# A DLRM tower with the pairs of three batch tiles taken through DRAM and twelve fields looked up by one-hot products

### Which function is being tuned?

```python
def reference(r_dense_features, ids, tbl_0, ..., tbl_25, W_top1, b_top1, W_top2, b_top2, W_top3):
    e = jnp.stack([tbl_0[ids[:, 0]], ..., tbl_25[ids[:, 25]]], axis=1)     # 512 x 26 x 128
    sd = jnp.einsum('bfd,bd->bf', e, r_dense_features)
    ss = jnp.einsum('bfd,bgd->bfg', e, e)
    iu, ju = jnp.triu_indices(26, k=1)
    z = jnp.concatenate([r_dense_features, sd, ss[:, iu, ju]], axis=1)     # 128 + 26 + 325
    h = jnp.concatenate([z, r_dense_features], axis=1)                     # 607 wide
    h = jnp.maximum(h @ W_top1 + b_top1, 0.0)                              # 512 wide
    h = jnp.maximum(h @ W_top2 + b_top2, 0.0)                              # 256 wide
    return h @ W_top3
```

### Which lines change?

PICKED goes from 11 to 12: a twelfth field is looked up by one-hot products, and 56 gathers are left. For the first three tiles the gram is no longer turned on TensorE: SyncE stores it to DRAM, laid out with the samples innermost, and eight rectangular loads (boxes) bring the pairs back with the pairs on the partitions. The order of the pairs inside the chunks is changed for that, and the rows of W_top1 are loaded in 26 pieces in the same order, behind the last table. The last tile still turns its pairs on TensorE. The gram has two buffers, the order of the work on TensorE is written out by hand, and some PSUM banks change their use.

```diff
-    PICKED = 11
+    PICKED = 12
...
-    slot_lots = [[0, 1, 2], [10, 11, 12, 13], [14, 15, 16, 17], [3, 4, 5], [7, 8]]
+    slot_lots = [[0, 1], [10, 11, 12, 13], [14, 15, 16, 17], [3, 4, 5], [7, 8]]
...
+    boxes = [(0, 4, 0, 0), (20, 2, 0, 104), (22, 2, 0, 116), (24, 2, 0, 124), (4, 4, 1, 0), (16, 4, 1, 88),
+             (8, 4, 2, 0), (12, 4, 2, 72)]
+    column_place = {c0 + i: P * chunk + p0 + i * (COLUMNS - c0) for c0, n, chunk, p0 in boxes for i in range(n)}
+    column_length = {c0 + i: COLUMNS - c0 for c0, n, chunk, p0 in boxes for i in range(n)}
+    assert sorted(column_place) == list(range(COLUMNS)) and sum(column_length.values()) == P * CHUNKS
+    weight_row = [PAIRS0 + sum(COLUMNS - k for k in range(c)) for c in range(COLUMNS)]
...
-    lots_after_lookup = {1: (0, 0), 2: (0, 1), 3: (0, 2), 5: (0, 3), 6: (0, 4), 7: (1, 0), 8: (1, 1), 9: (1, 2)}
-    lots_in_step = {
-        0: {"batches": [(1, 3)], "pairs": [(1, 4)]},
-        1: {"half": [(2, 0)], "products": [(2, 1), (2, 2)], "batches": [(2, 3)], "pairs": [(2, 4)]},
-        2: {"half": [(3, 0)], "products": [(3, 1), (3, 2)], "batches": [(3, 3)], "pairs": [(3, 4)]},
-        3: {},
-    }
-    assert LOTS == 5 and TILES == 4 and PICKED == 11
+    even_batches, odd_batches = [2, 4, 0, 6], [3, 1, 5]
+    chunk_needs = {2: (1, 1), 1: (2, 2), 0: (4, 3)}
+
+    lots_after_lookup = {1: (0, 0), 2: (0, 1), 3: (0, 2), 5: (0, 3), 6: (0, 4), 7: (1, 0), 8: (1, 1), 9: (1, 2), 10: (1, 3)}
+    assert LOTS == 5 and TILES == 4 and PICKED == 12
...
+        gram_store = [nc.dram_tensor(f"gram_store{t}", [QUADRANT, COLUMNS, P], F32, kind="Internal").ap()
+                      for t in range(LAST)]
...
-        gram = sb("gram", [P, COLUMNS, QUADS])
-        pairs = sb("pairs", [QUADS, GROUPS, PAIRS])
-        pairs_t = sb("pairs_t", [P, CHUNKS, P])
+        gram = sb("gram", [P, 2, COLUMNS, QUADS])
+        pairs = sb("pairs", [QUADS, GROUPS, CHUNKS * P])
+        pairs_t = sb("pairs_t", [P, TILES, CHUNKS, P])
...
-                if x == 5:
+                if x == 9:
                     for c, row in enumerate([0, DENSE1]):
                         sp.dma_start(w1_dense2[:, c, :], w_top1[row:row + D, :]).then_inc(w1_dense_loaded, 16)
-                if x == 6:
-                    sp.dma_start(w2[:], w_top2.rearrange("(c p) n -> p c n", p=P)).then_inc(w2_loaded, 16)
-                if x in (8, 9, 10):
-                    c = x - 8
-                    for p0, p1 in even_parts(chunk_rows[c]):
-                        row = PAIRS0 + P * c
-                        sp.dma_start(w1_pairs[p0:p1, c, :],
-                                     w_top1[row + p0:row + p1, :]).then_inc(w1_pairs_loaded, 16)
+            for c in range(COLUMNS):
+                n, row, (chunk, p0) = column_length[c], weight_row[c], divmod(column_place[c], P)
+                sp.dma_start(w1_pairs[p0:p0 + n, chunk, :], w_top1[row:row + n, :]).then_inc(w1_pairs_loaded, 16)
+            sp.dma_start(w2[:], w_top2.rearrange("(c p) n -> p c n", p=P)).then_inc(w2_loaded, 16)
+
+            for tile in range(LAST):
+                sp.wait_ge(product0_kept, tile + 1)
+                sp.wait_ge(product1_kept, tile + 1)
+                for j in range(GROUPS):
+                    sp.dma_start(gram_store[tile][:, :, QUADS * j:QUADS * (j + 1)],
+                                 gram[QUADRANT * j:QUADRANT * (j + 1), tile % 2, :, :]).then_inc(gram_stored[tile], 16)
+                sp.wait_ge(gram_stored[tile], 16 * GROUPS)
+                for c0, n, chunk, p0 in boxes:
+                    length, line = COLUMNS - c0, COLUMNS * P
+                    source = bass.AP(tensor=gram_store[tile].tensor, offset=(c0 + 1) * line + c0 * P,
+                                     ap=[[line + P, n], [line, length], [1, P]])
+                    sp.dma_start(pairs_t[p0:p0 + n * length, tile, chunk, :], source).then_inc(pairs_loaded[tile], 16)
...
+                    else:
+                        pe.wait_ge(product0_kept, tile)
+                elif tile:
+                    pe.wait_ge(product1_kept, tile)
...
-            for tile in range(LAST):
-                multiply(tile, 0)
-                if tile:
-                    layer2(tile - 1, range(M1))
-                else:
-                    look_up_rest(4, CELLS)
-                turn_lots_at(tile, "half")
-                multiply(tile, 1)
-                turn_lots_at(tile, "products")
-                layer1_dense(tile, range(0, 2))
-                turn_batches(tile, 0)
-                turn_batches(tile, 1)
-                layer1_dense(tile, range(2, M1))
-                turn_lots_at(tile, "batches")
-                turn_pairs(tile, 0)
-                turn_lots_at(tile, "pairs")
-                turn_pairs(tile, 1)
-                layer1_pairs(tile, 0)
-                turn_pairs(tile, 2)
-                layer1_pairs(tile, 1)
-                layer1_pairs(tile, 2)
+            multiply(0, 0)
+            look_up_rest(4, CELLS)
+            multiply(0, 1)
+            turn_lot(1, 4)
+            multiply(1, 0)
+            layer1_dense(0, range(M1))
+            turn_lot(2, 0)
+            multiply(1, 1)
+            turn_lot(2, 1)
+            turn_lot(2, 2)
+            layer1_dense(1, range(M1))
+            turn_lot(2, 3)
+            turn_lot(2, 4)
+            multiply(2, 0)
+            for c in range(CHUNKS):
+                layer1_pairs(0, c, c == CHUNKS - 1)
+            multiply(2, 1)
+            turn_lot(3, 0)
+            layer2(0, range(M1))
+            turn_lot(3, 1)
+            for c in range(CHUNKS):
+                layer1_pairs(1, c, c == CHUNKS - 1)
+            layer1_dense(2, range(M1))
+            turn_lot(3, 2)
+            layer2(1, range(M1))
+            turn_lot(3, 3)
+            for c in range(CHUNKS):
+                layer1_pairs(2, c, c == CHUNKS - 1)
+            turn_lot(3, 4)
 
             multiply(LAST, 0)
+            layer2(2, range(M1))
+            multiply(LAST, 1)
             layer1_dense(LAST, range(0, 2))
-            multiply(LAST, 1)
+            turn_batches(0)
+            turn_batches(1)
             layer1_dense(LAST, range(2, M1))
-            turn_batches(LAST, 0)
-            turn_batches(LAST, 1)
-            layer2(LAST - 1, range(M1))
-            turn_pairs(LAST, 0)
+            turn_pairs(2)
+            turn_pairs(1)
+            layer1_pairs(LAST, 2, False)
+            layer1_pairs(LAST, 1, False)
+            turn_pairs(0)
             layer3(0)
-            turn_pairs(LAST, 1)
+            layer1_pairs(LAST, 0, True)
             layer3(1)
-            layer1_pairs(LAST, 0)
-            turn_pairs(LAST, 2)
-            layer1_pairs(LAST, 1)
-            layer1_pairs(LAST, 2)
             layer2(LAST, range(M1))
-            layer3(LAST - 1)
+            layer3(2)
             layer3(LAST)
...
+            def keep_product0(tile):
                 dve.wait_ge(product_made, 2 * tile + 1)
-                if tile:
-                    dve.wait_ge(quads_turned, 2 * tile)
-                keep_product(nc.vector.tensor_copy, 0).then_inc(product0_kept, 1)
...
+            keep_product0(0)
+            keep_product0(1)
+            keep_even_lot(2, 0)
+            keep_even_lot(2, 2)
+            keep_even_lot(2, 4)
+            keep_product0(2)
+            keep_even_lot(3, 1)
+            keep_even_lot(3, 3)
+            keep_product0(LAST)
+
+            dve.wait_ge(quads_turned, 1)
+            dve.wait_ge(pairs_zeroed, 1)
+            keep_batch(nc.vector.tensor_copy, 2).then_inc(quads_even_kept, 1)
+            keep_batch(nc.vector.tensor_copy, 4).then_inc(quads_even_kept, 1)
+            keep_pairs(2, 0)
+            keep_batch(nc.vector.tensor_copy, 0).then_inc(quads_even_kept, 1)
+            keep_batch(nc.vector.tensor_copy, 6).then_inc(quads_even_kept, 1)
+            keep_pairs(0, 2)
...
+            keep_product1(0)
+            keep_odd_lot(1, 4)
+            keep_product1(1)
+            keep_odd_lot(2, 1)
+            keep_odd_lot(2, 3)
+            act.wait_ge(columns_ready, 1)
+            keep_h1(0)
+            keep_product1(2)
+            keep_odd_lot(3, 0)
+            keep_h2(0)
+            keep_h1(1)
+            keep_odd_lot(3, 2)
+            keep_h2(1)
+            keep_odd_lot(3, 4)
+            keep_h1(2)
+            keep_h2(2)
+            keep_product1(LAST)
+
+            act.wait_ge(quads_turned, 2)
+            act.wait_ge(pairs_zeroed, 1)
+            keep_batch(nc.scalar.copy, 3).then_inc(quads_odd_kept, 1)
+            keep_batch(nc.scalar.copy, 1).then_inc(quads_odd_kept, 1)
+            keep_batch(nc.scalar.copy, 5).then_inc(quads_odd_kept, 1)
+            act.wait_ge(pairs_turned, 2)
+            nc.scalar.copy(pairs_t[:, LAST, 1, :], pairs_ps[1]).then_inc(pairs_kept[1], 1)
+            keep_h1(LAST)
```

### What did one profiled run look like?

The page is one execution under the profiler, slowest core; times in us unless marked ns, Lnnn a source line. Parts: engine busy times, 40 slices in busy tenths (PEclk is TensorE's granted clock), DMA queues, the critical chain, the costliest instruction groups (busy, mean ns, idle before and its releaser), DMA issues.

```text
span 153.0 us, 3759 instructions
## 1 busy us (share of the span) xinstructions
PE 107.5 (70%) x1591; PEld 90.3 (59%) x1591; DVE 66.5 (43%) x172; ACT 72.7 (48%) x149; POOL 69.0 (45%) x66
## 2 busy tenths in 40 slices
PE   5999995999898942111110103989968999997994
PEld 4788774887776830010000003979957988886993
DVE  3997997998969500000000000264227215612521
ACT  3899999999999910000000000063427335523610
POOL 4788887987778777777777720000000000000000
PEclk9999999999999997555555555599999999999999
DMA  4997999999961212222221210000000000000000
GB/s 129 250 222 217 250 270 237 281 235 247 220 168 36 56 51 51 55 56 57 56 51 51 51 34 0 4 4 0 4 4 0 4 4 4 4 4 4 0 2 1
DMA packets 6946, 12.92 MB, mean 84 GB/s; under 512 B 1945, under 2 KB 3988, under 8 KB 6930
## 3 DMA queue, kind: packets, MB, share of 16 engines
q1 hardware_dynamic: 5010, 8.76, 23.5%
q0 software_dynamic: 1920, 3.94, 10.5%
HBM read 12.68 MB, written 0.01 MB: 83 GB/s over the span
## 4 chain that ended last, share of the span: by engine, by line
PE 40%; issue 34%; ACT 19%; DMA 4%; SPq 1%; DVE 0%
PE product L408 10%; ACT distance L701 7%; PE sums L465 7%; ACT high L690 5%; PE quad L329 5%; PE sums L480 5%; DMA table<-in_tbl 4%; PE turned L390 3%; PE quad L425 2%; PE product L441 2%; ACT one_hot L705 2%; ACT pairs L244 2%; PE sums L452 2%; ACT feat L234 1%; PE sums L441 1%
## 5 line engine op out<-in xcount | busy, mean ns | idle before, releaser
L309 POOL DMA_INDIRECT rows<-in_tbl,index x60 | 68.4, 1141 | 19.2 <-issue 18.0
L408 PE MATMUL product<-feat 128*27 128x27 f32 x1024 | 16.6, 200 | 36.0 <-issue 36.0
L408 PEld LDWEIGHTS product<-feat 128*27 128x27 f32 x1024 | 13.2, 111 | 39.7 <-issue 39.0
L329 PE MATMUL quad<-one_hot,high 125*128 125x512 f32 (+1 forms) x96 | 27.0, 404 | 1.2 <-issue 0.8
L600 DVE TENSOR_SCALAR one_hot<-id_wide,row_number 125x512 fp32r<-125x512 f16 x65 | 27.2, 484 | 1.4 <-ACT id_wide L682 1.4
L239 ACT COPY gram<-product 128x416 f32<-128x416 f32 x4 | 2.0, 505 | 50.4 <-PE product L408 50.4
L329 PE MATMUL quad<-one_hot,low 125*128 125x512 f32 (+1 forms) x96 | 24.0, 378 | 0.0
L329 PEld LDWEIGHTS quad<-one_hot,high 125*128 125x128 f32 x96 | 17.6, 200 | 5.9 <-issue 2.3
L618 DVE COPY feat<-quad 128x256 f32<-128x256 f32 x1 | 0.6, 644 | 46.1 <-PE quad L329 46.1
L329 PEld LDWEIGHTS quad<-one_hot,low 125*128 125x128 f32 x96 | 18.1, 194 | 3.3
L244 DVE COPY pairs<-quad 32x104 f32<-32x104 f32 (+13 forms) x56 | 11.8, 210 | 9.0 <-PE quad L425 8.2
(11 more groups left out here) (55 smaller groups left out, 89.4 us busy)
## 6 DMA issues: line engine op xcount, KB each, us to landing
table<-in_tbl SPq DMA_DIRECT2D x11, 448.0 KB
rows<-in_tbl,index POOLq DMA_INDIRECT x60
id_wide<-id_spread SPq DMA_DIRECT2D x8, 112.0 KB
table<-in_tbl SPq DMA_DIRECT2D x11, 52.0 KB
w_dense<-in_W_top SPq DMA_DIRECT2D x2, 256.0 KB
w<-in_W_top SPq DMA_DIRECT2D x1, 512.0 KB
w_pairs<-in_W_top SPq DMA_DIRECT2D x2, 256.0 KB
rows<-in_r_dense_features SPq DMA_DIRECT2D x1, 256.0 KB
```

The source lines that it names most:

```text
L309: nc.gpsimd.indirect_dma_start(out=rows[:, tile, r, :], out_offset=None, in_=tables[f], in_offset=bass.IndirectOffsetOnAxis(ap=index[:, ti ...
L329: return pe.matmul(looked_up[(x + (h or 0)) % 2][:, b], part[:, x % 2, D * c:D * (c + 1)], one_hot[:, x % 2, c, b], start=(n == 0 and c == ...
L408: mm = pe.matmul(product[bank][QUADRANT * j:QUADRANT * j + SLOTS, q, 0:SLOTS], f, f, start=True, stop=True)
```

### What were the times without the change?

| | before |
|---|---|
| time, median of 3 runs | 155.95 us (153.01 to 156.98) |
| profiled execution, its own time | 154.84 us |
| its span | 153.0 us |
| TensorE matmul busy | 107.5 us (70%) |
| VectorE / ScalarE / GpSimd busy | 66.5 / 72.7 / 69.0 us |
| chain that ended last | TensorE 40%, issue 34%, ScalarE 19%, DMA 4% |

### What was expected?

Gathers were taken to hold back the products, then TensorE to set the pace. 153.0 less 5 (gathers), 4 to 5 net (pairs), 1 (last stage) was put near 144 span, about 147 timed; predicted 147.5 us, range 141 to 157.

### Did it help?

Run time went down by 1.5%.

| | before | changed |
|---|---|---|
| time, median of 10 runs each | 154.7 us (153.01 to 156.98) | 153.05 us (150.66 to 156.03) |
| ratio, 95% interval | | 0.9847 (0.9776 to 0.9918) |
| profiled execution, its own time | 154.84 us | 153.47 us |
| its span | 153.0 us | 151.6 us |

The change makes the kernel faster by 1.5%, 0.8 to 2.2% by the interval. I had forecast 147.5 us.

What follows compares the result with a forecast made beforehand.

Steps and rivals of the forecast that it cites:

- The end of the gathers frees the products: Ahead of the products on TensorE: four gathers fewer, about 1.25 us apiece, bring full rate 5 us earlier, near 89.7.
- The twelfth lookup fits into the idle stretch: Ahead of the products on TensorE: the added lookup is more work there but fits into the idle time; no size given.
- 12 us leave TensorE for three tiles: Turning of the pairs on TensorE: 3.3 us plus about 1 us more, 4 us a tile, 12 us in all, go away.
- That last stage: Last tile, which keeps its way, 18.3 us from 134.67 to the end: the sum takes 1 us off as shorter.
- A trip of 11 us that gives half of it back: Pairs through DRAM: about 11 us a trip, one behind another, third landing near 124, half of the 12 us given back.
- the sum: Whole kernel: 153.0 less 5, less some 4 to 5 net, less 1: span near 144, about 147 us timed.
- The strongest way to the other side: Trips through DRAM: small stores cost twice as much, 17 us a trip, third landing near 142, 165 us; slower overall 0.18.

### Why was the prediction wrong: the trips through DRAM saved half of what I forecast and cost nearly twice?

The main cause of the outcome: the products of the gram came forward by 6.2 us, some 4 of them by the four gathers fewer, and the way of the pairs through DRAM, a trip of one store in four parts and eight loads per tile, took 4.8 back. These trips saved 6.4 us of TensorE's time and cost 11.2: SyncE issues twelve DMAs per tile at 0.6 to 0.7 us each, TensorE waits for the pairs, 7.1 us in all, and then does part of its sums at a lower clock. As changed the kernel took 153.05 us, where the kernel before took 154.7. With the trips left out it took 141.66 us (one run). With four of a tile's eight loads issued by GpSimd it took 148.2, where the kernel before took 153.73, and the stage from the first products at full rate to the end fell from 63.0 to 57.9 us: that SyncE's issue of the loads is part of the cost is shown. How the rest of the cost divides between the issue of the stores, the landings and the start of the first trip is not.

- **The end of the gathers frees the products: right in mechanism.** I forecast full rate 5 us earlier, near 89.7; it came 6.2 earlier, at 88.57. With 15 gathers left out of the kernel before, it began at 74.23 us in place of 94.76. With twelve fields in the kernel before and nothing else changed, it began at 90.81, 4.0 earlier, and the time was 152.27 us against 154.68. With the trips in both kernels, it began at 92.88 with 60 gathers and at 88.57 with 56, 4.3 earlier. One profile can't price this to the microsecond: with 56 gathers the last one ended between 83.3 and 86.7 us in five profiles, with 60 at 87.7 and 89.3 in two. (The row of the gathers, 68.4 us busy and 19.2 of gaps for 60, gives 1.46 us apiece and not the 1.25 that I took from it; the trace has one every 1.25 us.)
- **The twelfth lookup fits into the idle stretch: right.** With twelve fields in the kernel before, the lookup was added ahead of the products, and they still reached full rate 4.0 us earlier.
- **12 us leave TensorE for three tiles: too large, near twice.** I took the 3.3 us between the transposes of the gram and the first sums, and 1 us more, as time that goes away. In that window TensorE also did matmuls of the dense part of layer 1 (L452) and turned gathered blocks of the next tile (L390), work that stays; its timeline in the kernel before is below this item. With the trips left out the stage behind the products took 51.8 us in place of 58.2: 6.4 us, the kept last tile's new order included. That last stage, for which I took off 1 us, takes 17.8 us from 133.79 to the end, 0.5 less than the 18.3 before.

```profile
115.42 0.61 PE L452 MATMUL sums<-dense_t,w_dense 128*128 128x128 f32 x4
115.87 0.49 PE L390 MATMUL turned<-ident,rows 128*128 128x128 f32 x3
...
117.02 0.44 PE L390 MATMUL turned<-ident,rows 128*128 128x128 f32 x2
```

- **A trip of 11 us that gives half of it back: this is the step that failed.** The length came out, by luck: the three trips took 33.5 us from the first issue (94.86) to the last landing (128.32), 11.2 each. But I had made it of 3328 pieces at 32 ns, a price taken from the 512-byte rows of the gathers, 6.7 us, and of the ends of two transfers, for which I had no row. The pieces took 12.8 ns, 2.7 us on 16 engines, so they were the cheap part. What I left out was the issue: four stores and eight loads one after another on SyncE, some 8 us of each trip. I also had the trips start too early. The third landing near 124 puts the first issue at 91, 1.3 us behind the full rate at 89.7; it came 6.3 us behind it, after the rest of the first tile's products, the last lookup and the copies. So the third tile's sums began at 128.37 us, where they began at 117.77 with the trips left out. The trips cost 11.2 us (63.0 - 51.8), where I gave back half of 12, and more than the 6.4 that they save: a loss of 4.8 where I had a gain of 4 to 5. With the trips but eleven fields the kernel took 158.0 us against 154.68.
- **That a wait costs more than its length was not in the sum.** Behind the last wait the sums of a tile took 4.47 us in place of 2.84, with a granted clock of 0.72 of full speed in that stretch. Waits of 7.1 us and 3.1 us of slower sums (4.34, 2.94 and 4.47 us for the three tiles, against 2.94, 2.84 and 2.84 without trips) make up 10.2 of the 11.2 us.
- **The sum did not add up.** Half of 12 us is 6, not 4 to 5, and 153.0 less 5, less 4 to 5, less 1 is 142 to 143, not 144. With the measured terms it is 153.0 - 6.2 - 6.4 + 11.2 = 151.6 us.
- **The strongest way to the other side** was small stores at twice the cost and 165 us. Nothing of the kind happened in the changed kernel. It came about, by another cause, where the four stores were made one and half of the loads were issued by GpSimd: the one store left the end marks of 4 DMA engines, where each of the four left 16, it landed after 12.0 us in place of 6.05, and the kernel took 167.24 us.

The Trainium skill, "DMA: Bandwidth & Descriptors", section "Specifications", states that transfers need 512 bytes or more for the full rate. The trace agrees as far as it goes: 128 bytes in 12.8 ns are 10 bytes per ns and engine, 512-byte rows in 32 ns are 16. But a lower rate per byte is not a higher price per piece, and I carried the price of the row over to the piece.

What stays open: why products and lookups get through so slowly while gathers are issued behind about 50 us, and not before, when gathers ran as well and the lookups kept TensorE full. The runs show that it ends with the gathers; what holds the engines is not named by any row.

### What carries over to other kernels?

Price a way through DRAM by its DMA issues first: count them per step, multiply by the issue time that the timeline of the issuing queue shows (0.6 to 0.7 us here), and add the landings; the pieces come after that. Then ask when the first trip can start and when its reader would be ready without it: that difference, and not the trip's length, is the cost. Where one queue issues them all, sharing them with an idle engine may be worth more than merging them, and a merged DMA should keep an outer dimension that spreads over all engines. When work is moved off an engine, count only that engine's own instructions in the window, since its other work fills the same gaps.

### What I had not expected of the hardware

- Merging four stores of 104 KB into one doubled the time from the first issue to the landing, 12.0 us against 6.05, at the same bytes and pieces.
- A store in pieces of 128 bytes cost 12.8 ns a piece on an engine, less than half of the 32 ns of a gathered 512-byte row.
- While gathers were issued, results of lookups reached ScalarE late in the profile of the changed kernel: its copies waited 27.0 us in three waits, the longest 14.5, one of them for matmuls that the trace has as done 20 us before. In four other profiles with 56 gathers these copies waited 2.2 us at most, and the products were slow themselves.
